# Linear attention with two experts of eight on one core: the first three tiles' q divided in place, three tiles earlier

**Trace summary.** How to read it: one execution, slowest core, us unless ns; L and a number is a source line. 1 busy time by engine, 2 the same in 40 slices (tenths; PEclk the granted TensorE clock), 3 DMA queues, 4 the chain that set the end, 5 groups by cost and what they waited for, 6 DMA issues and landing times.

```text
span 458.5 us, 7284 instructions
## 1 busy us (share of the span) xinstructions
PE 442.1 (96%) x2208; PEld 354.9 (77%) x2208; DVE 334.7 (73%) x687; ACT 140.8 (31%) x301; POOL 118.1 (26%) x157
## 2 busy tenths in 40 slices
PE   5999998999999999998999999999999999999997
PEld 2677777887888888576788888888888888888886
DVE  7777888865794454989968778777786877885643
ACT  1745554244333334540221220221222122022010
POOL 0134444343344355110211220120121022012111
PEclk9999999999999999999999999999999999999999
DMA  7999000002000000500011001101101100110001
GB/s 289 384 386 395 14 0 0 1 0 91 2 1 0 0 0 23 206 1 24 26 44 46 23 23 46 45 1 46 46 2 44 46 23 23 46 47 24 1 23 47
DMA packets 14575, 28.52 MB, mean 62 GB/s; under 512 B 1120, under 2 KB 1376, under 8 KB 14560
## 3 DMA queue, kind: packets, MB, share of 16 engines
q1 hardware_dynamic: 14560, 28.34, 17.3%
HBM read 24.14 MB, written 4.19 MB: 62 GB/s over the span
## 4 chain that ended last, share of the span: by engine, by line
PE 84%; DVE 6%; POOL 4%; issue 2%; ACT 2%; DMA 1%; POOLq 0%; SPq 0%; DVEq 0%; ACTq 0%
PE bank L997 31%; PE bank L1126 7%; PE bank L1127 6%; PE bank L1143 6%; PE bank L1158 6%; PE bank L1152 6%; PE bank L1153 6%; PE bank L982 3%; PE bank L1183 3%; PE bank L1048 2%; PE bank L976 2%; PE bank L1080 2%; PE bank L1133 2%; PE bank L1105 1%; POOL var_eps L333 1%
## 5 line engine op out<-in xcount | busy, mean ns | idle before, releaser
L333 POOL TENSOR_SCALAR var_eps<-mean_var 128x1 f32<-128x1 f32 x32 | 16.4, 512 | 228.0 <-DVE mean_var L668 227.8
L997 PE MATMUL bank<-w_hi,hT_hi 128*128 128x512 f32 x192 | 55.6, 411 | 0.0
L1126 PE MATMUL bank<-wa_hi,hT_hi 128*128 128x512 f32 x128 | 54.1, 423 | 0.1
L997 PE MATMUL bank<-w_lo,hT_hi 128*128 128x512 f32 x192 | 51.7, 391 | 0.1
L997 PE MATMUL bank<-w_hi,hT_lo 128*128 128x512 f32 x192 | 51.5, 390 | 0.0
L1127 PE MATMUL bank<-wa_lo,hT_hi 128*128 128x512 f32 x128 | 50.1, 392 | 0.0
L1152 PE MATMUL bank<-wb_hi,sT_hi 128*128 128x512 f32 x112 | 43.6, 389 | 0.0
L1153 PE MATMUL bank<-wb_lo,sT_hi 128*128 128x512 f32 x112 | 43.6, 389 | 0.0
L997 PEld LDWEIGHTS bank<-w_lo,hT_hi 128*128 128x128 f32 x192 | 36.0, 188 | 8.4 <-DVE w_lo L686 0.5
L997 PEld LDWEIGHTS bank<-w_hi,hT_lo 128*128 128x128 f32 x192 | 36.0, 188 | 7.7
L682 DVE TENSOR_TENSOR hT_lo<-bank,hT_hi 128x512 fp32r<-128x512 f32 x32 | 22.1, 690 | 26.4 <-ACT hT_hi L443 26.4
(11 more groups left out here) (134 smaller groups left out, 847.7 us busy)
## 6 DMA issues: line engine op xcount, KB each, us to landing
xq<-x SPq DMA_DIRECT2D x18, 256.0 KB, 2.6
wmod_raw<-wmod SPq DMA_DIRECT2D x4, 1024.0 KB, 15.1
out<-xq SPq DMA_DIRECT2D x15, 256.0 KB, 2.0
wmod_raw<-wmod SPq DMA_DIRECT2D x4, 512.0 KB, 5.1
wo_f<-wo SPq DMA_DIRECT2D x2, 1024.0 KB, 10.5
wa_raw<-wa SPq DMA_DIRECT2D x1, 2048.0 KB, 17.4
xq<-x SPq DMA_DIRECT2D x1, 2048.0 KB, 20.0
wb_raw<-wb SPq DMA_DIRECT2D x1, 2048.0 KB, 9.2
```

What stands on the lines that cost most here:

```text
L997: last = mm(dst, part[:, cols(k)], w_of(k), start=(part is hi and w_of is w_hi_of and k == 0), stop=(part is passes[2][0] and w_of is pass ...
L1126: mm(up_ps[j][:], hT_hi[:, cols(k)], wa_hi[:, k, cols(j, C)], start=(k == 0), stop=False)
```

**Old kernel.**

| | before |
|---|---|
| median of 3 runs | 460.8 us (460.11 to 460.85) |
| profiled execution's own time | 460.23 us |
| its span | 458.5 us |
| TensorE matmul busy (PE) | 442.1 us, 96% |
| TensorE weight load busy (PEld) | 354.9 us, 77% |
| VectorE busy (DVE) | 334.7 us, 73% |
| ScalarE busy (ACT) | 140.8 us, 31% |
| GpSimd busy (POOL) | 118.1 us, 26% |
| chain that ended last | PE 84%, DVE 6%, POOL 4% |

**Computes.**

```python
mod = (silu(c) @ wmod).reshape(2, 6, 1, 512)          # sa, ca, ga, sb, cb, gb
h = layernorm(x) * (1 + ca) + sa                      # x: 2 x 1024 x 512
q, k = elu(h @ Wq.T) + 1, elu(h @ Wk.T) + 1           # 16 heads of 32
v = h @ Wv.T
kv = einsum('bhtd,bhte->bhde', k, v)
z = 1 / (einsum('bhtd,bhd->bht', q, k.sum(axis=2)) + 1e-6)
out = einsum('bhtd,bhde,bht->bhte', q, kv, z)         # q divided by its sum z
x = x + ga * (out @ Wo.T)
h = layernorm(x) * (1 + cb) + sb
combine = top-2-of-8 softmax weights of (h / |h|) @ router
x = x + gb * sum_e combine[:, e] * (h @ Wa[e] @ Wb[e])
```

**Patch.** VectorE divides q of tiles 0, 1 and 2 while the first phase works on tiles 11, 12 and 13, after `phi_k` and before `rest_of_hT` of each, and writes the result over q in `xq` instead of into `qz`, since `qz` lies in the place of modulation rows that the first phase still reads. TensorE transposes these three tiles from `xq`. As q is read there until then, x of these tiles is loaded again only after the transpose (`qz_transposed`) and no longer after the division (`qz_ready`). The three divisions at their old places go away. Two loops with constant counts (VectorE's tiles 11 to 13, and SyncE's reloads 1 to 3) are written out.

```diff
+        EARLY = 3
...
             def reload_x(n):
-                sp.wait_ge(qz_ready, n + 1)
+                sp.wait_ge(qz_transposed if isinstance(n, int) and n < EARLY else qz_ready, n + 1)
                 sp.dma_start(xq[:, n, :], x_t[:, n, :]).then_inc(x_again, 16)
...
-            with sp.Fori(1, LAG) as n:
+            for n in range(1, LAG):
                 reload_x(n)
...
+            def divide_q(n, out):
+
+                ksum = mods[:, CA, n // TB, :]
+                wait(dve, q_ksum_ready, n)
+                nc.vector.tensor_tensor(q_ksum[:], xq[:, n, :], ksum, ALU.mult).then_inc(q_ksum_ready, 1)
+                dve.wait_ge(q_ksum_ready, n + 1)
+                nc.vector.tensor_reduce(den[:], q_ksum[:].rearrange("p (h d) -> p h d", d=DH), AX.X,
+                                        ALU.add).then_inc(den_step, 1)
+                dve.wait_ge(den_step, 3 * n + 1)
+                nc.vector.tensor_scalar(den_eps[:], den[:], DEN_EPS, None, ALU.add).then_inc(den_step, 1)
+                dve.wait_ge(den_step, 3 * n + 2)
+                nc.vector.reciprocal(z[:], den_eps[:]).then_inc(den_step, 1)
+                dve.wait_ge(den_step, 3 * n + 3)
+                if not isinstance(n, int) or n > EARLY:
+                    wait(dve, qz_transposed, n)
+                nc.vector.tensor_tensor(out.rearrange("p (h d) -> p h d", d=DH),
+                                        xq[:, n, :].rearrange("p (h d) -> p h d", d=DH),
+                                        z[:].unsqueeze(2).broadcast_to((P, H, DH)), ALU.mult).then_inc(qz_ready, 1)
+
+            def normalise_q(n):
+                divide_q(n, qz[:])
+
+            def early_q(n):
+
+                dve.wait_ge(ksum_ready, 1)
+                divide_q(n, xq[:, n, :])
+
-            def tile(i, b, d=None, row=None, gate=None, wo=None):
+            def tile(i, b, d=None, row=None, gate=None, wo=None, early=None):
...
                 if wo is not None:
                     gate_wo(wo)
+                if early is not None:
+                    early_q(early)
 
                 rest_of_hT(i + 1)
                 phi_q(i)
...
-            with dve.Fori(TB + 3, NT - 2) as i:
-                tile(i, 1)
+            for n in range(EARLY):
+                tile(TB + 3 + n, 1, early=n)
             tile(NT - 2, 1, wo=1)
...
-            dve.wait_ge(ksum_ready, 1)
-            normalise_q(0)
             phi_k(NT - 1)
             rest_of_qz(0)
             phi_q(NT - 1)
-            normalise_q(1)
             mask_kv(1)
             add_attention(0)
             norm_2(0, 1)
...
             rest_of_hT(NT + 1)
             dve.wait_ge(ksum_ready, B)
-            normalise_q(2)
             rest_of_s(0)
             rest_of_wb(0)
             top2(1)
...
+                rows = xq[:, n, :] if isinstance(n, int) and n < EARLY else qz[:]
                 for k in range(KC):
-                    last = nc.tensor.transpose(t_ps[:, cols(k)], qz[:, cols(k)], ident[:])
+                    last = nc.tensor.transpose(t_ps[:, cols(k)], rows[:, cols(k)], ident[:])
                 last.then_inc(qz_transposed, 1)
```

**Forecast.** TensorE was taken to bound the kernel up to 183 us and from about 224 us, VectorE setting the pace at places between. Third division 1.5 plus second 0.4 gave 1.9 us less: 458.9 us, between 458.0 and 460.0.

**Effect.** The kernel needs nearly the same time, 0.37% less.

The kernel after the change takes 458.74 us (median of 6 runs, 458.38 to 459.11) against 460.48 us before (6 runs beside it, 460.06 to 460.85): 1.74 us less, a ratio of 0.9963 with a 95% interval of 0.9950 to 0.9975.

The account below looks back on a forecast made before the run.

Parts of the forecast that it names:

- The idle time takes the divisions: First phase, three tiles: a 2.54 us division fits VectorE's 3.79 us wait before the rest of hT, leaving about 1.2 us.
- without a gap up to 183 us: First phase: TensorE runs without a gap up to 183 us, about 9.5 us a tile in the second batch, while VectorE idles.
- The third division brings less than its length: Between the first tile's scaling and sT rest: removing this division starts the second tile's top two chain about 1.5 us earlier.
- one limit behind it: Second tile's top two must await its logits, whose transpose ends at 207.80 us; VectorE began at 209.32 us.
- The wait that the forecast named, for the fourth division: Early second phase: TensorE idled 1.79 us for this division; the 1.5 us earlier chain carries through it to the second scaled product.
- 0.4 of the 0.7 us: Weight loads waited 0.35 us for qz and 0.35 us before the second batch's M; 0.4 us counted as won.
- The first division brings nothing where it stood: At its old place TensorE is busy, so moving the first division gives nothing.
- The later load of x: First tile's x is loaded about 1.5 us later, after the transpose, delaying the down weights' load by some tenths; no wait expected.
- the tenths: Load of the down weights held up by some tenths of a us by the first tile's later x load.
- The strongest way to a slower kernel: GpSimd slows the three early divisions, TensorE loses 1 us a tile: 3 lost against 1.9 won, 461.9 us; slower: chance 0.04.

**Why the prediction was right.**

**The outcome and its cause.** Three divisions of q, each about 2.5 us of VectorE work, were moved from the turn between the phases into VectorE's idle time in earlier tiles, and the kernel went from 460.48 to 458.74 us, 1.74 us less; 458.9 was forecast, in a range of 458.0 to 460.0. The main cause is the third tile's division, which no longer stands in a VectorE chain that held up TensorE: with that division alone moved, the kernel took 459.3 us against 460.8, a ratio of 0.9966 (0.9952 to 0.9979), and the stretch of TensorE from the end of the first phase to the second tile's scaled transpose was 1.50 us shorter. With the first two alone moved the ratio was 0.9992 (0.9983 to 1.0001), which does not resolve a change of the time, and the stretch was 0.41 us shorter in the trace. All three made it 1.86 us shorter (182.31 to 221.54 us, against 182.24 to 223.33), about the sum. With only the two loops written out and every division at its old place the ratio was 0.9996 (0.9986 to 1.0005), so the gain is not theirs.

**The idle time takes the divisions, as forecast.** The forecast put each division into a wait of VectorE before the rest of hT and expected it to delay nothing. In the second of the three tiles that wait fell from 3.79 to 1.22 us, and it is still ScalarE that ends it. TensorE took 38.20 us for the four tiles around the three divisions, before and after. (The forecast's "without a gap up to 183 us" holds from 87 us on, which is all that it needs: TensorE was busy for 96.00 of 96.00 us from there, and for 25.07 of 27.00 us from 60 to 87 us.) Moved work is free where the engine stood idle and something else still comes last.

**The third division brings less than its length, as forecast, but the wait that takes most of the rest was not in the forecast.** It took 2.54 us and 1.5 came back. The forecast named one limit behind it: the second tile's top two can't begin before its logits are transposed. By its numbers VectorE would have been there 1.0 us too early, and the remaining 1.5 us would be won. The logits are indeed what comes last: top two began 0.04 us after their transpose, at 207.52 instead of 209.32 us. This is 1.80 us earlier, of which 0.32 come from TensorE, whose transpose of the logits itself starts earlier (207.25 instead of 207.57). But VectorE waited only about 0.12 us for them, and 0.85 us before that, for ScalarE's upper part of the first tile's sT. The size of the term held because this wait ended just before the logits would have stopped VectorE; the forecast had not priced it, and that much was luck.

**Where TensorE got the 1.5 us.** The wait that the forecast named, for the fourth division, fell from 1.79 to 0.89 us, and the stretch from the first tile's down product to that division's transpose from 3.78 to 2.86 us, 0.92 less. The other part it did not name: TensorE no longer waits 0.26 us for the lower part of the third tile's transposed qz, and the stretch around that, from the first tile's scaled transpose to its down product, fell from 10.98 to 10.42 us, 0.56 less.

**The second division brings 0.4 of the 0.7 us that weight loads had waited, as forecast.** The product that makes the second batch's M starts at 187.27 instead of 187.65 us, though this execution was 0.07 us later at the end of the first phase. One of its inputs, `kv_sb`, was made by VectorE right behind the division and was ready only at 187.39 us; now VectorE starts it at 184.23. From there to the first tile's scaled transpose some of it goes again (it starts at 202.54 instead of 202.86, 0.32 us earlier).

**The first division brings nothing where it stood, as forecast, though only the trace says so.** TensorE was busy without a gap there: from the last product of k and v to the start of the last part of the first tile's attention it took 3.61 us after (182.31 to 185.92) and before (182.24 to 185.85). It was not moved alone.

**The later load of x costs nothing, and does not hold up the down weights.** The forecast had the first tile's x loaded about 1.5 us later and the load of the down weights behind it some tenths later, without harm. The load of x was issued at 179.75 instead of 178.09 us, but that of the weights at 182.56 instead of 182.49, in both kernels 0.09 us after the end of TensorE's last q product, for which SyncE's list waits at that point. So the tenths did not come. The addition of the first tile's attention was still released by TensorE.

**The strongest way to a slower kernel did not come, though its first step did.** The forecast feared that GpSimd's work would slow the divisions so far that TensorE loses 1 us in each of the three tiles. From its first start to its last end a division took 2.95 us in the second of these tiles and 2.62 us at its old place (203.32 to 205.94); the difference lies in two instructions that overlap GpSimd's work. TensorE lost nothing. GpSimd paid too: its sum of k in that tile went from 1.29 to 1.60 us and its split of the up weights from 1.28 to 1.50 us. All of it fell into time that nothing waited for.

**What the profile's shares hide.** Over the span VectorE was busy for 73% and TensorE for 96%, and the gain was still on VectorE. The Trainium skill, Perfetto Trace Analysis, under Optimization Strategy, says that a kernel can have several regimes with different most-contended engines and that interleaving them may help. This case agrees: from 201.5 to 223.3 us VectorE was busy for 20.07 of 21.80 us before and TensorE for 18.02, and work moved from there into a stretch where VectorE stood idle brought the time.

**What the change left.** TensorE still waits 1.01 us for the first tile's scaled product, 0.89 us for the fourth division, and 0.54 us for the second tile's scaled product. Moving more was not tried.

**What to carry to other kernels.**

Look for the stretch where a second engine sets the pace for a few tiles, above all at the turn between two phases, and ask of each piece of work in it whether its inputs were ready a phase earlier; here three divisions were, and moving them took nothing from TensorE. Price such a move by the waits behind it and not by the length of the work, and look at every input of the pieces that move up: 2.54 us taken out of the chain were worth 1.5 us, as VectorE then waited 0.85 us for ScalarE's sT and about 0.1 us for the logits. The first division, in front of which TensorE had no wait, brought nothing that the trace shows.

**What the runs showed of the hardware.**

GpSimd and VectorE slow some of each other's work where it overlaps. In the second of the early tiles VectorE's small addition to the sums (128x16) took 0.44 us beside GpSimd's work and 0.17 to 0.18 us without it, and GpSimd's addition of k took 1.60 us beside the division and 1.29 us without it. VectorE's reduction of 128x512 beside the same addition was not slowed (0.69 us in either place). GpSimd's timeline of the kernel after:

```profile
150.70 1.60 POOL L348 TENSOR_TENSOR k_acc<-k_acc,k_sb 128x512 f32<-128x512 f32 x1 [1.63 <-DVE k_sb L714]
152.25 0.60 POOL L354 CAST wa_hi<-wa_raw  x1
153.04 1.50 POOL L356 TENSOR_TENSOR wa_lo<-wa_raw,wa_hi  x1 [0.19 <-POOL wa_hi L354]
```

Before, the same three lines took 1.29, 0.61 and 1.28 us. The largest case stands in the second phase, with or without the change: the first product of the fifth division, which reads two tiles of 128x512, took 1.54 us beside GpSimd's addition to x, against 0.68 us in the divisions shown above. The timeline of the kernel after:

```profile
222.29 1.30 POOL L408 TENSOR_TENSOR xq<-xq,ffn 128x512 f32 x1 [0.70 <-DVE ffn L900]
...
222.60 1.54 DVE L732 TENSOR_TENSOR q_ksum<-xq,mods 128x512 f32<-128x512 f32 x1
```

The Trainium skill, GPSIMD Engine Reference, under Key points, says that GpSimd shares its SBUF interfaces with VectorE and contends with VectorE instructions that run in a 2-port performance mode or have two SBUF inputs. The trace agrees for the product with two inputs; in which mode the small addition ran, no trace here shows.

TensorE's steps of the second phase lasted 16.34 us in six of the seven profiled executions and 16.39 us in one, at a granted clock of 1.00 in either and with the other engines in the same places. Over twelve steps these 0.05 us come to about 0.6 us, a third of what the change is worth. The spans of the first profiled execution of each kernel alone would have put the gain at 1.2 us.
